# The tail of the last batch in another order, in a two-layer recurrent attention kernel

## The edit

The residual of batch 3 is computed in two parts of heads, 0 to 13 before the last head's outputs are there and 14 and 15 after. The old sums stand elsewhere, GpSimd's last `shift` stands ahead of the last expert sum and the products from the fifth on, the router's exponential stands ahead of the projections' copies on ScalarE (behind a trial exponential that writes a column nobody reads), the 7 new dots are made in two halves of two tiles, and ScalarE does the gating of all eight experts of the tail's tiles, two tiles before the softmax's exponential and two behind it.

```diff
-        IN_HEADS = 6
+        IN_HEADS = 4
+        FIRST_OLD = TPB * PAIRS - TPB - 2
@@ old_slot
-            return TPB * n + i - (TPB * PAIRS - IN_HEADS)
+            return TPB * n + i - FIRST_OLD
@@ GpSimd, in the loop over pairs and behind it
-                    if (at, i) in ((11, 2), (13, 0), (14, 2), (15, 2)):
+                    if (at, i) in ((11, 2), (13, 0), (14, 2)) or ((at, i) == (15, 2) and n < PAIRS - 1):
                         expert_sum(b, {11: 0, 13: 1, 14: 2, 15: 3}[at])
-                    if old_slot(n, i) >= 0:
+                    if 0 <= old_slot(n, i) < IN_HEADS:
                         old_dots(old_slot(n, i))
+            expert_sum(NB - 2, TPB - 1)
             for p in range(IN_HEADS, OLD):
                 old_dots(p)
@@ ScalarE, tail
+            act.activation(exp_try[:, :], eps_col[:, :], ACT.Exp)
             xn_out(last, B(4))
+            router_exp(last)
             ...
             for i in range(TPB):
                 act.wait_ge(S["qkvd"], TPB * last + i + 1)
                 act.activation(l1[:, last, i, :], B(QKV3[i])[:, 0:3 * D], ACT.Copy).then_inc(S["qkvb"], 1)
-            router_exp(last)
+            def late_experts(i):
+                act.wait_ge(S["gate"], NB)
+                for half in range(2):
+                    act.wait_ge(S["moed"], 2 * (TPB * last + i) + half + 1)
+                    for e in range(MOE_DVE):
+                        at = half * MOE_DVE + e
+                        ins = act.activation(late_moe[i][:, at * D:(at + 1) * D], B(MOE3[i][half])[:, e * D:(e + 1) * D],
+                                             ACT.Copy, scale=gate[:, i, at:at + 1])
+                ins.then_inc(S["gated"], 1)
+            for i in range(2):
+                late_experts(i)
             act.wait_ge(S["pmax"], 1)
             act.activation(sc, sc, ACT.Exp, scale=SCALE).then_inc(S["pexp"], 1)
-            for i in range(TPB):
-                gate_experts(last, i, B(MOE3[i][1]))
+            for i in range(2, TPB):
+                late_experts(i)
@@ VectorE, in the loop over pairs and behind it
-                    if old_slot(n, i) >= 1:
+                    if 1 <= old_slot(n, i) <= IN_HEADS:
                         old_sums(old_slot(n, i) - 1)
+            # over: reciprocal of heads lo..hi; divided, gated_out: times it, times o_all; added: residual into x
+            early = H - GROUP
+            d = over(0, early)
+            d = divided(0, early, d)
+            d = gated_out(0, early, d)
+            d = added(0, early, d)
+            old_sums(IN_HEADS)
+            old_sums(IN_HEADS + 1)
             outputs(PAIRS // 2 - 1)
-            denominators(last)
-            ...
-            summed = result0(last, 0, TPB)
-            spread = spreads(last, 0, TPB, summed)
+            d = over(early, H)
+            d = divided(early, H, d)
+            d = gated_out(early, H, d)
+            d = added(early, H, d)
+            spread = spreads(last, 0, TPB, d)
             after(variances(last, 0, TPB, spread))
             dve.sem_inc(S["x2_ready"], 1)
-            for p in range(IN_HEADS - 1, OLD):
-                old_sums(p)
             norm_factors(last)
             ...
             moe_gate(last - 1)
+            for p in range(IN_HEADS + 2, OLD):
+                old_sums(p)
             ranked = router_max(last)
             router_gate(last, ranked)
-            dve.wait_ge(S["qkvb"], T)
-            ...
+            for half in range(2):
+                t, h = slice(2 * half, 2 * half + 2), slice(2 * half * H, (2 * half + 2) * H)
+                dve.wait_ge(S["qkvb"], T - TPB + 2 * half + 2)
+                q3 = l1[:, last, t, 0:D].unsqueeze(1).to_broadcast([P, NB, 2, D])
+                k3 = l1[:, last, t, D:2 * D].unsqueeze(1).to_broadcast([P, last, 2, D])
+                a = mark(dve.tensor_tensor(dots[:, last, :, t], q3, l1[:, :, t, D:2 * D], ALU.mult))
+                b = mark(dve.tensor_tensor(dots[:, 0:last, last, t], l1[:, 0:last, t, 0:D], k3, ALU.mult))
+                after(a)
+                dve.tensor_reduce(sc[:, last, :, h], dots[:, last, :, t].rearrange("p m i (h d) -> p m (i h) d", d=DH),
                                   AX.X, ALU.add).then_inc(S["dots_sum"], 1)
+                after(b)
+                dve.tensor_reduce(sc[:, 0:last, last, h], dots[:, 0:last, last, t].rearrange("p n i (h d) -> p n (i h) d", d=DH),
+                                  AX.X, ALU.add).then_inc(S["dots_sum"], 1)
             ...
-            for i in range(2):
-                late_experts(i)
             dve.wait_ge(S["pexp"], 1)
             ...
-            for i in range(2, TPB):
-                late_experts(i)
```

More of the change, by code:

```diff
@@ L107, in build @@
         eps_col = sb("eps_col", [P, 1])
+        exp_try = sb("exp_try", [P, 1])
         xn = sb("xn", [P, T, D])
@@ L802, in gate_experts @@
                 act.wait_ge(S["moed"], 2 * k + 2)
-                room = late_moe[i][:, L:] if b == NB - 1 else gated
-                if b < NB - 1:
-                    act.wait_ge(S["moe_part"], k)
+                act.wait_ge(S["moe_part"], k)
                 for e in range(MOE_DVE, E_CNT):
                     at = (e - MOE_DVE) * D
-                    ins = act.activation(room[:, at:at + D], src[:, at:at + D], ACT.Copy, scale=gate[:, i, e:e + 1])
+                    ins = act.activation(gated[:, at:at + D], src[:, at:at + D], ACT.Copy, scale=gate[:, i, e:e + 1])
                 ins.then_inc(S["gated"], 1)
@@ L1182, in _, with over, divided, gated_out @@
                         experts(b, {10: 0, 12: 1, 13: 2, 14: 3}[at], B(7))
-                    if old_slot(n, i) >= 1:
+                    if 1 <= old_slot(n, i) <= IN_HEADS:
                         old_sums(old_slot(n, i) - 1)
             last = NB - 1
-            outputs(PAIRS // 2 - 1)
-            denominators(last)
[L1189 to L1192, removed]
-            summed = result0(last, 0, TPB)
-            spread = spreads(last, 0, TPB, summed)
+            fh, oh = heads(batch(ffn, last)), batch(o_all, last)
+            def over(lo, hi):
+                dve.wait_ge(S["o_evac"], (NB * H - H + hi) // GROUP)
+                return mark(dve.reciprocal(den[:, :, lo:hi], oh[:, :, lo:hi, DH]))
+            def divided(lo, hi, dens):
+                after(dens)
+                return mark(dve.tensor_tensor(fh[:, :, lo:hi], fh[:, :, lo:hi],
+                                              den[:, :, lo:hi].unsqueeze(3).to_broadcast([P, TPB, hi - lo, DH]), ALU.mult))
+            def gated_out(lo, hi, ready):
+                after(ready)
+                return mark(dve.tensor_tensor(fh[:, :, lo:hi], fh[:, :, lo:hi], oh[:, :, lo:hi, 0:DH], ALU.mult))
+            def added(lo, hi, ready):
+                after(ready)
+                xl, fl = batch(x, last)[:, :, lo * DH:hi * DH], batch(ffn, last)[:, :, lo * DH:hi * DH]
+                return mark(dve.scalar_tensor_tensor(out=xl, in0=fl, scalar=DEQ ** 3 / 4, in1=xl, op0=ALU.mult, op1=ALU.add))
+            early = H - GROUP
[5 more added lines that the diff above has]
+            old_sums(IN_HEADS + 1)
+            outputs(PAIRS // 2 - 1)
+            d = over(early, H)
[3 more added lines that the diff above has]
+            spread = spreads(last, 0, TPB, d)
             after(variances(last, 0, TPB, spread))
             dve.sem_inc(S["x2_ready"], 1)
-            for p in range(IN_HEADS - 1, OLD):
-                old_sums(p)
             norm_factors(last)
@@ L1205, in _ @@
             moe_gate(last - 1)
+            for p in range(IN_HEADS + 2, OLD):
+                old_sums(p)
             ranked = router_max(last)
             router_gate(last, ranked)
-            dve.wait_ge(S["qkvb"], T)
[L1209 to L1219, removed]
+            for half in range(2):
[7 more added lines that the diff above has]
+                dve.tensor_reduce(sc[:, last, :, h], dots[:, last, :, t].rearrange("p m i (h d) -> p m (i h) d", d=DH),
                                   AX.X, ALU.add).then_inc(S["dots_sum"], 1)
-            dve.wait_ge(S["dots_sum"], OLD + 1 + last)
+                after(b)
+                dve.tensor_reduce(sc[:, 0:last, last, h], dots[:, 0:last, last, t].rearrange("p n i (h d) -> p n (i h) d", d=DH),
+                                  AX.X, ALU.add).then_inc(S["dots_sum"], 1)
+            dve.wait_ge(S["dots_sum"], OLD + TPB)
             link(dve.tensor_tensor(two, sc[:, :, 0:2], sc[:, :, 2:4], ALU.max))
@@ L1631, in sum_experts @@
             def sum_experts(i):
-                pe.wait_ge(S["moe_own"], T - TPB + i + 1)
                 pe.wait_ge(S["gated"], T - TPB + i + 1)
```

## The program it belongs to

```python
x = L0_attn_w
xn = _layernorm(x)
s = _L0_attn_ref(xn, ...)   # 16 heads of 8, relative positions: softmax((AC + rel_shift(BD)) * scale) @ v
g = _silu(_L0_ffn_ref(xn, ...))            # gated feed-forward, 384 hidden
x = x + s * g
xn = _layernorm(x)
s = _L1_attn_ref(xn, ...)   # qkv; for each row and head a softmax over the 4 batches; projection
g = _silu(_L1_ffn_ref(xn, ...))            # router: top 2 of 8 experts, Wi[e] @ Wo[e], weighted sum
x = x + s * g
```

## The kernel as it stood

| | |
|---|---|
| median of 3 runs | 630.41 us (629.9 to 634.74) |
| profiled execution | 628.54 us, span 626.5 us |
| TensorE busy in the span | 499.1 us (80%) |
| VectorE busy | 389.5 us (62%) |
| ScalarE busy | 341.1 us (54%) |
| GpSimd busy | 256.2 us (41%) |
| mean granted TensorE clock | 0.894 of full speed |

### Profiler output for the unedited kernel

The page is one execution under the profiler, slowest core; times in us unless marked ns, Lnnn a source line. Parts: engine busy times, 40 slices in busy tenths (PEclk is TensorE's granted clock), DMA queues, the critical chain, the costliest instruction groups (busy, mean ns, idle before and its releaser), DMA issues.

```text
span 626.5 us, 10734 instructions
## 1 busy us (share of the span) xinstructions
PE 499.1 (80%) x3333; PEld 319.6 (51%) x3333; DVE 389.5 (62%) x978; ACT 341.1 (54%) x658; POOL 256.2 (41%) x372
## 2 busy tenths in 40 slices
PE   4553868799868789988898899898879988855684
PEld 1311545576635547655555576555557655423373
DVE  2541656655656675676577657655875685644996
ACT  3431655647656466755666666546675655422220
POOL 2801434334536453444555434445553445741000
PEclk9855788989979889999998899989999999975885
DMA  7579999999998999999999999999999999500002
GB/s 209 164 277 337 304 301 379 372 361 277 360 357 324 348 379 354 367 388 357 359 335 363 368 331 336 368 375 356 336 350 353 346 373 378 214 0 1 0 1 67
DMA packets 87819, 185.17 MB, mean 296 GB/s; under 512 B 8252, under 2 KB 37436, under 8 KB 87420
## 3 DMA queue, kind: packets, MB, share of 16 engines
q1 hardware_dynamic: 86148, 183.01, 83.8%
q10 hardware_dynamic: 1520, 1.22, 0.7%
q0 software_dynamic: 96, 0.26, 0.2%
HBM read 90.09 MB, written 94.37 MB: 294 GB/s over the span
## 4 chain that ended last, share of the span: by engine, by line
PE 45%; DMA 17%; DVE 15%; ACT 9%; issue 7%; SPq 3%; POOL 3%; ACTq 0%; POOLq 0%; DVEq 0%
PE bank L1404 10%; DMA windows<-work 8%; PE bank L1340 8%; PE bank L1416 7%; PE bank L1394 4%; PE bank L1460 4%; DMA qv_parts<-qkv_st 3%; PE bank L1486 3%; ACT work L746 2%; DMA qv_st<-qv_parts 2%; DVE work L1012 2%; DMA work<-l_rows 2%; PE bank L1372 2%; DVE xn L1112 2%; DVE arena L341 2%
## 5 line engine op out<-in xcount | busy, mean ns | idle before, releaser
L579 POOL TENSOR_SCALAR work<-work,s_max 128x512 f32<-128x512 f32 x256 | 184.1, 719 | 266.3 <-DVE s_max L1012 265.5
L760 ACT ACTIVATE arena<-bank 128x512 f32<-128x512 f32 x256 | 152.2, 606 | 110.5 <-PE bank L1404 109.9
L746 ACT ACTIVATE work<-bank 128x512 f32<-128x512 f32 x192 | 114.4, 598 | 96.4 <-PE bank L1340 73.5
L1012 DVE CUSTOM_DVE_ANT_0 work<-bank,arena 128x512 f32<-128x512 f32 x172 | 117.6, 684 | 75.7 <-PE bank L1394 75.6
L1404 PE MATMUL bank<-small,work 128*128 128x128 f32 x1024 | 160.2, 280 | 5.0 <-POOL work L579 4.5
L1404 PEld LDWEIGHTS bank<-small,work 128*128 128x128 f32 x1024 | 131.3, 145 | 49.3 <-issue 19.0
L1340 PE MATMUL bank<-rp_st,qv_st 72*128 72x128 bf16 (+2 forms) x768 | 122.4, 270 | 33.8 <-DMA qv_st<-qv_parts 15.5
L992 DVE COPY work<-bank 128x512 f32<-128x512 f32 x128 | 88.2, 689 | 59.4 <-PE bank L1340 53.7
L1340 PEld LDWEIGHTS bank<-rp_st,qv_st 72*128 72x128 bf16 x768 | 63.7, 105 | 101.0 <-issue 54.7
L1394 PE MATMUL bank<-k_st,qu_st 72*128 72x512 bf16 x256 | 100.4, 392 | 2.3 <-DVE s_max L1012 1.4
L1012 DVE CUSTOM_DVE_ANT_0 work<-bank,w_nat 128x512 f32<-128x512 f32 x84 | 57.4, 685 | 37.1 <-PE bank L1394 37.0
(11 more groups left out here) (189 smaller groups left out, 474.2 us busy)
## 6 DMA issues: line engine op xcount, KB each, us to landing
windows<-work SPq DMA_DIRECT2D x128, 640.0 KB, 9.4
arena<-windows SPq DMA_DIRECT2D x43, 1024.0 KB, 10.1
w_nat<-windows SPq DMA_DIRECT2D x21, 1024.0 KB, 9.6
qv_st<-qv_parts SPq DMA_DIRECT2D x96, 48.0 KB
qu_st<-qu_parts SPq DMA_DIRECT2D x96, 48.0 KB
k_st<-k_parts SPq DMA_DIRECT2D x96, 48.0 KB
l_rows<-qkv_st SPq DMA_DIRECT2D x3, 768.0 KB, 11.4
work<-l_rows SPq DMA_DIRECT2D x1, 2304.0 KB, 11.7
```

What stands on the lines that cost most here:

```text
L579: pool.tensor_scalar(s_sb[:, U % 4, :], s_sb[:, U % 4, :], -1.0, s_max[:, U % 8:U % 8 + 1], ALU.mult, ALU.add).then_inc(S["shifted"], 1)
L746: act.activation(raw_spot(g), raw_bank(g), ACT.Copy).then_inc(S["raw_act"], 1)
L760: act.activation(probT[:, n % 2, :, i * P:(i + 1) * P], B(2 + U % 2).rearrange("p (c q) -> p c q", c=TPB), ACT.Exp, scale=SCALE).then_inc( ...
L1012: dve.tensor_tensor_reduce(s_sb[:, U % 4, :], B(U % 2), bd[n % BD_RING][:, i, :], -1.0, BIG, ALU.add, ALU.min, s_max[:, U % 8:U % 8 + 1]). ...
```

## Expected

One serial chain, mostly on VectorE behind the last head, was taken to set the end; gains of 2.3, 2.0, 3.6, about 5.0 and 1.3 us made 14.2 us, 13.4 us after charges, predicting 617.0 us (614.3 to 620.8).

## Timing with the edit

Faster: a run takes 1.4% less time than it did.

| | before | after |
|---|---|---|
| median, first comparison | 630.15 us (4 runs, 627.81 to 634.74) | 621.9 us (4 runs, 620.04 to 624.07) |
| ratio to before | | 0.9861 (95% interval 0.9817 to 0.9905) |
| profiled execution, span | 628.54 us, 626.5 us | 622.67 us, 620.9 us |
| pairs: first to last add of scores | 60.54 to 549.93 (489.4 us) | 59.92 to 556.73 (496.8 us) |
| tail: last add of scores to the end | 76.5 us | 64.15 us |

The kernel is 1.4% faster, 8.3 us of the 13.4 us that were forecast. The last two rows, from the two traces, already say most of it: the tail is 12.4 us shorter, and the pairs, which have the same instructions ahead of pair 62, took 7.4 us longer in this execution. ("Tail" is from here on what lies behind the start of the last add of scores.)

The account below looks back on a forecast made before the run.

Parts of the forecast that it names:

- The last shift ahead of the expert sum and the products: GpSimd, last head: the shift moves ahead of 3.0 us of other work; with VectorE's sum 0.7 us later, 2.3 us gained.
- The residual in two parts: Last output copy to statistics' end, 4.5 us: 14 of 16 heads done while VectorE waits, estimated gain 2.0 us.
- The old sums moved from between statistics and norm factors: VectorE, 564.08 to 568.17: sums moved into idle time leave only the square root and a reciprocal, gain 3.6 us.
- The router's exponential first and the dots in halves: Router: VectorE idled 4.96 us for the exponential; it would start on the first two copied tiles, gain about 5.0 us.
- The charges of 0.8 us: Set against the 14.2 us: trial exponential delaying the transposed input's copy by 0.3 us, and halved dots' extra fixed starts.
- The gating off VectorE: Tail's end: the last two products, from 596.77 on, leave VectorE, gain 1.3 us.
- Taking the tail's gain straight off the median: Whole kernel: the 13.4 us left of the tail's gains gave 617.0 us, range 614.3 to 620.8.
- The way to no gain: Tail: strided half dots at half speed, 7.9 us more, and scalings holding the exponential by 4 us; then about 629 us.

## Review

### Why the prediction was right in the mechanism and too large in the time

The main cause of the measured gain: behind the last head one batch runs through a serial chain on VectorE, and the change takes waits out of that chain. From the last add of scores to the end the kernel before took 76.5 us, the changed one 64.15, 64.36 and 64.14 us in three traces, 12.4 us less in the first. The time fell by less, 8.3 us in the first comparison (630.15 to 621.9 us), mostly because the 64 pairs ahead of the tail vary from one execution to the next, from 490.3 to 496.8 us in the changed kernel alone, which the forecast did not allow for; about 2 us of the difference stay open.

- **The last shift ahead of the expert sum and the products: forecast 2.3 us, measured 2.2 us.** Right. In the first trace TensorE's last outputs came another 1.7 us sooner, at a granted clock of 1.00 instead of mostly 0.5. That was worth next to nothing: in another trace of the same program the clock fell in spite of the same wait of 0.79 us, the products took 1.94 us as before, and the tail was only 0.2 us longer, since VectorE's copy of these outputs stood behind an old sum that ended no sooner. The Trainium skill ("TensorE: Matmul & The Clock Gate", Part 1: The HAM clock gate) says that the clock depends on how busy the engine has been. These traces neither bear that out nor speak against it; they show that the length of the last wait alone does not decide.
- **The residual in two parts: forecast 2.0 us, measured 0.8 us.** This is the term of the sum that was mis-sized. Of the last two heads' four small operations, one product of 64 elements took 1.17 us instead of 0.23 us, since GpSimd was in an old product. With GpSimd held still there the product took 0.23 us, so GpSimd was the cause; in another trace of the unedited kernel the neighbouring product met GpSimd's and took 1.22 us, and this one 0.23 us. The two old sums put ahead of the last output copy were not free either: the second waited for a product of GpSimd, and with it put behind the statistics the copy came 1.2 us earlier. But GpSimd's held products then fell on the normalization, which took 1.51 us instead of 0.60 us, and the tail shrank by only 1.1 us, to 63.08 us.
- **The old sums moved from between statistics and norm factors: forecast 3.6 us, measured 3.6 us.** Right. With three of the four put back the tail was 2.4 us longer, 66.51 us.
- **The router's exponential first and the dots in halves: forecast about 5.0 us, measured 4.7 us.** Right. With this part alone undone the tail was 68.37 us, 4.2 us longer. The charges of 0.8 us that the forecast set against the sum, for a held-up copy and more fixed starts, were for small things indeed: the copy waited 0.3 us behind the trial exponential, within the 4.7 us, and the dots took 0.14 us more.
- **The gating off VectorE: forecast 1.3 us, measured 1.1 us.** Right, and the scalings on ScalarE ended 3.9 us before the softmax's exponential. This part and the shift were not undone by themselves; their gains are read from the two traces.
- **Taking the tail's gain straight off the median, with a range of 2.7 us below and 3.8 us above: this is the step that failed.** It took the pairs as constant. Two executions of the changed kernel, nothing edited, had pairs of 496.8 and 490.3 us; in both the DMA engines were busy 0.97 of that time, at 341 and 346 GB/s. The first traces of the two kernels happened to have 489.4 and 496.8 us. All 16 times of the unedited changed kernel lie between 614.6 and 624.1 us with a mean of 620.5 us; 31 of the kernel before lie between 625.7 and 635.5 us with a mean of 630.6 us (a 32nd took 636.8 us): 10.1 us apart, with a standard error of about 0.9 us (from standard deviations of 2.9 and 2.6 us). So of the 5.1 us between the forecast gain of 13.4 us and the 8.3 us of the first comparison, 1.0 us lies in the tail, about 2.3 us between the tail's gain and that of all the times, and about 1.9 us are the chance of the first four times of each.
- **Open:** those 2.3 us between 10.1 and 12.4 us. They may be scatter (the standard error is 0.9 us), or the new column, which moves the buffers: added alone to the kernel before it cost 0.46% (0.13 to 0.79%), while the changed kernel without it had a mean of 620.4 us in 12 runs, or 619.2 us without the two longest, which is too close to 620.5 us to tell. What makes the pairs' time vary wasn't tried.

The way to no gain that the forecast named, slow strided halves and a late exponential behind the scalings, did not come: the halves took 8.11 us against 7.97 us in one piece.

### What to carry to other kernels

In a serial tail, add up waits between named operations of the trace and the gain can be forecast closely, here 13.4 us against 12.4 us. But forecast the time of the whole from the spread of its runs, and give the range that spread, when the stage ahead varies as these pairs do. And where an operation waits for two things, count what the later one sets: 1.7 us on TensorE were worth 0.2 us here. Work that "fits into idle time" ahead of a waited-for operation fits only if what feeds it is there: follow its producer too. When GpSimd and VectorE share a stretch, look for operations that take several times as long as their neighbours of the same shape, and ask what else such a product will fall on before moving it.

### What was not expected of the hardware

- VectorE and GpSimd hold each other up in some operations. A VectorE product of 64 elements per partition took 1.17 us beside a GpSimd product and 0.23 us without one; two normalizations took 1.51 us beside GpSimd products and 0.60 us without; GpSimd's addition of 256 elements took 1.17 us beside VectorE's residual and 0.74 us elsewhere. Beside GpSimd's product VectorE's output copy (0.22 us) and its sum over 512 elements (0.69 us) took no longer than elsewhere. The Trainium skill ("SBUF — State Buffer", SBUF: two separate sides) says that the two share a pair of ports as an exclusive lock held for a whole instruction, which VectorE needs only in certain operations, those with two inputs in SBUF among them. The numbers agree with it.
- TensorE's granted clock behind one and the same wait differed between executions. Behind 0.79 us of waiting the products of the values took 1.06 to 1.07 us in six traces of the changed kernel and its variants, and 1.94 and 1.68 us in two others; behind 3.00 us they took 1.94 and 1.93 us in the two traces of the kernel before, with and without the new column. What decides it is open.
- The same program's pairs, with the DMA engines busy 0.97 of the time, took 490.3 to 496.8 us in three executions, while its tail, a serial chain mostly on VectorE, repeated within 0.3 us.
